# Query columns dealt to score tiles by stride, and the log sums written to their rows by transfers from 32-byte pieces

**Profile.** One profiled execution on the slowest core, in us unless ns is written; L12 is line 12 of the kernel. 1 busy time (PEld: TensorE's weight loads), 2 busy tenths in 40 slices (PEclk: granted clock), 3 DMA queues, 4 the chain that ended last, 5 costly groups with the idle time before them and its releaser, 6 DMA issues.

```text
span 339.3 us, 6269 instructions; the slowest of 8 cores (334.8 to 339.3 us)
## 1 busy us (share of the span) xinstructions
PE 322.5 (95%) x2062; PEld 212.7 (63%) x2062; DVE 268.6 (79%) x510; ACT 255.5 (75%) x396; POOL 164.6 (49%) x376
## 2 busy tenths in 40 slices
PE   7998989999999999999999989999999999999895
PEld 6877878656666566666665655756656655544662
DVE  3527785998899999889889889899999986655732
ACT  2325598778889989888887879899999985641782
POOL 4481170454673675347566446745543445452300
PEclk9997699999999999999999999999999999997999
DMA  7799708014008344530420734047040030000022
GB/s 195 176 298 251 175 11 180 4 31 109 18 9 180 72 100 97 120 85 1 96 60 1 170 79 99 15 112 177 11 93 18 16 94 4 15 2 12 1 86 102
DMA packets 14290, 28.62 MB, mean 84 GB/s; under 512 B 4370, under 2 KB 9138, under 8 KB 14130
## 3 DMA queue, kind: packets, MB, share of 16 engines
q1 hardware_dynamic: 13250, 26.92, 32.8%
q10 hardware_dynamic: 1008, 1.30, 1.4%
HBM read 6.08 MB, written 1.57 MB: 23 GB/s over the span
## 4 chain that ended last, share of the span: by engine, by line
PE 70%; DVE 11%; issue 6%; ACT 5%; DMA 4%; SPq 2%; POOL 1%; DVEq 0%; ACTq 0%; POOLq 0%
PE ps L968 12%; PE ps L930 11%; PE ps L949 11%; PE ps L996 11%; DVE neg_s L1201 5%; PE ps L869 5%; DVE attn L1220 4%; PE ps L877 4%; PE ps L786 3%; ACT neg_s L709 2%; PE ps L1060 2%; DMA q_st<-q_lo 2%; PE ps L1072 2%; PE ps L1086 2%; PE ps L1030 2%
## 5 line engine op out<-in xcount | busy, mean ns | idle before, releaser
L1220 DVE CUSTOM_DVE_ANT_0 attn<-ps,attn 128x1024 f32<-128x1024 f32 x96 | 117.1, 1220 | 28.3 <-PE ps L968 26.1
L709 ACT ACTIVATE neg_s<-neg_s,neg_max 128x1024 f32<-128x1024 f32 x96 | 110.5, 1152 | 27.8 <-DVE neg_s L1201 25.4
L1201 DVE TENSOR_SCALAR_CACHE_REDUCE neg_s<-ps 128x1024 f32<-128x1024 f32 x96 | 116.4, 1215 | 4.3 <-PE ps L930 4.3
L698 ACT ACTIVATE attn<-ps 128x1024 f32<-128x1024 f32 x96 | 97.5, 1016 | 9.5 <-PE ps L949 9.0
L564 POOL TENSOR_TENSOR crec<-csum,minus_one 128x1 f32<-128x1 f32 x96 | 52.8, 550 | 83.4 <-DVE csum L1220 83.2
L968 PE MATMUL ps<-gb_st,ga_st 96*128 96x512 f32 x192 | 70.6, 449 | 0.8 <-DVE csum L1220 0.6
L930 PE MATMUL ps<-k_st,q_st 96*128 96x512 f32 x186 | 64.7, 430 | 4.7 <-DVE neg_s L1201 3.5
L949 PE MATMUL ps<-q_st,k_st 98*128 98x512 f32 x192 | 63.0, 409 | 1.8 <-DVE csum L1220 1.5
L996 PE MATMUL ps<-attn,vc 128*32 128x256 f32 x768 | 51.8, 385 | 0.4 <-POOL vc L573 0.4
L930 PEld LDWEIGHTS ps<-k_st,q_st 96*128 96x128 f32 x186 | 31.3, 193 | 24.6 <-DVE neg_s L1201 19.8
L949 PEld LDWEIGHTS ps<-q_st,k_st 98*128 98x128 f32 x192 | 33.8, 189 | 17.7 <-ACT attn L698 8.7
(11 more groups left out here) (116 smaller groups left out, 339.0 us busy)
## 6 DMA issues: line engine op xcount, KB each, us to landing
k_st<-k_hi SPq DMA_DIRECT2D x24, 128.0 KB, 2.4
q_st<-q_hi SPq DMA_DIRECT2D x24, 128.0 KB, 2.3
ga_st<-g_hi SPq DMA_DIRECT2D x24, 128.0 KB, 2.3
gb_st<-g_hi SPq DMA_DIRECT2D x24, 128.0 KB, 2.4
k_st<-k_lo SPq DMA_DIRECT2D x12, 128.0 KB, 2.5
q_st<-q_lo SPq DMA_DIRECT2D x12, 128.0 KB, 2.5
ga_st<-g_lo SPq DMA_DIRECT2D x12, 128.0 KB, 2.3
gb_st<-g_lo SPq DMA_DIRECT2D x12, 128.0 KB, 2.3
```

The source lines that it names most:

```text
L698: act.activation(attn[:, j % RING, :], wide(st_bank(j)), ACT.Exp).then_inc(st_exp, 1)
L709: act.activation(neg_s[:, s % COPIES, :], neg_s[:, s % COPIES, :], ACT.Exp, bias=neg_max[:, s:s + 1], scale=-1.0, accum_out=row_sum[:, s:s ...
L1201: dve.tensor_scalar(neg_s[:, s % COPIES, :], wide(s_bank(s)), -1.0, 3.4e38, ALU.mult, ALU.min, accum_out=neg_max[:, s:s + 1]).then_inc(s_m ...
L1220: dve.tensor_tensor_reduce(a, wide(gg_bank(j)), a, 1.0, 1e-8, ALU.mult, ALU.add, csum[:, j:j + 1]).then_inc(a_ok, 1)
```

**Starting point.**

| what | value |
|---|---|
| time, median of 3 | 339.83 us (338.52 to 340.01) |
| the profiled execution: its time, its span | 341.07 us, 339.3 us |
| spans of the 8 cores | 334.8 to 339.3 us |
| granted TensorE clock, by core | 0.98 to 1.0 |
| TensorE products, weight loads | 322.5 us (95%), 212.7 us (63%) |
| VectorE, ScalarE, GpSimd | 268.6 us (79%), 255.5 us (75%), 164.6 us (49%) |
| chain that ended last | TensorE 70%, VectorE 11%, issue 6%, ScalarE 5%, DMA 4% |
| DMA packets, of them under 512 bytes | 14290, 4370 |

**Task.**

```python
q, k, v = split(layernorm(x) @ W_qkv)                    # 12 heads of 32 channels, n = 1024 tokens
attn = softmax(q @ k.T * scale)                           # over the keys
gw = softmax(q @ gp.T / softplus(t_param))                # 20 groups per head
attn = attn * (gw @ gw.T)
attn = attn / (attn.sum(axis=2) + 1e-08)                  # over the queries
x = x + (attn @ v) @ W_proj
x = x + gelu(layernorm(x) @ kron(c_fc_1, c_fc_2).T) @ kron(c_proj_1, c_proj_2).T
```

**Modification.** Tile t of a head now takes every eighth query, t, t+8, t+16 and so on, as the stationary operand of its scores; in head 0 it takes every fourth one of one half of the queries. Partition n of `neg_lse` then holds the log sums of eight adjacent queries (four and four in head 0). GpSimd rounds them and forms the rest, without a turn, and the transfers write from each partition a piece of 32 bytes of a row (in head 0 two transfers for each row, of 16-byte pieces). The turn on TensorE and the two instructions on VectorE are gone, as are the 12 entries of the list `SIDE`; so two early projections change banks.

```diff
--- before.py
+++ after.py
@@ -109,17 +109,17 @@
 
 SIDE = [
     ("v", 0, 0, over(0, 3)), ("g", 0, 0, (4,)), ("g", 0, 1, (5,)), ("q", 1, 0, over(6, 2)),
-    ("lse", 0, 0, (8,)), ("v", 0, 1, over(8, 3)), ("q", 1, 1, over(11, 2)), ("m", 0, 0, (13,)), ("logit", 1, 0, (14,)), ("logit", 1, 1, (16,)),
-    ("lse", 1, 0, (17,)), ("k", 1, 0, every_other(18, 2)), ("k", 1, 1, every_other(22, 2)), ("lse", 2, 0, (25,)),
-    ("v", 1, 0, every_other(26, 3)), ("g", 1, 0, (32,)), ("lse", 3, 0, (33,)), ("g", 1, 1, (34,)),
-    ("v", 1, 1, every_other(36, 3)), ("lse", 4, 0, (41,)), ("q", 2, 0, every_other(42, 2)),
-    ("q", 2, 1, every_other(46, 2)), ("lse", 5, 0, (49,)), ("k", 2, 0, every_other(50, 2)),
-    ("k", 2, 1, every_other(54, 2)), ("lse", 6, 0, (57,)), ("logit", 2, 0, (58,)), ("logit", 2, 1, (60,)),
-    ("v", 2, 0, every_other(62, 2)), ("lse", 7, 0, (65,)), ("g", 2, 0, (66,)), ("g", 2, 1, (68,)),
-    ("v", 2, 1, every_other(70, 2)), ("lse", 8, 0, (73,)),
-    ("proj", 0, 0, (74, 74)), ("proj", 0, 1, (76, 76)), ("proj", 0, 2, (78, 78)), ("proj", 0, 3, (80, 80)), ("lse", 9, 0, (81,)),
-    ("proj", 1, 4, (82, 82, 84, 84)), ("proj", 1, 5, (86, 86, 88, 88)), ("lse", 10, 0, (89,)),
-    ("proj", 1, 6, (90, 90, 92, 92)), ("proj", 1, 7, (94, 94, 96, 96)), ("lse", 11, 0, (97,)),
+    ("v", 0, 1, over(8, 3)), ("q", 1, 1, over(11, 2)), ("m", 0, 0, (13,)), ("logit", 1, 0, (14,)), ("logit", 1, 1, (16,)),
+    ("k", 1, 0, every_other(18, 2)), ("k", 1, 1, every_other(22, 2)), 
+    ("v", 1, 0, every_other(26, 3)), ("g", 1, 0, (32,)), ("g", 1, 1, (34,)),
+    ("v", 1, 1, every_other(36, 3)), ("q", 2, 0, every_other(42, 2)),
+    ("q", 2, 1, every_other(46, 2)), ("k", 2, 0, every_other(50, 2)),
+    ("k", 2, 1, every_other(54, 2)), ("logit", 2, 0, (58,)), ("logit", 2, 1, (60,)),
+    ("v", 2, 0, every_other(62, 2)), ("g", 2, 0, (66,)), ("g", 2, 1, (68,)),
+    ("v", 2, 1, every_other(70, 2)), 
+    ("proj", 0, 0, (74, 74)), ("proj", 0, 1, (76, 76)), ("proj", 0, 2, (78, 78)), ("proj", 0, 3, (80, 80)), 
+    ("proj", 1, 4, (82, 82, 84, 84)), ("proj", 1, 5, (86, 86, 88, 88)), 
+    ("proj", 1, 6, (90, 90, 92, 92)), ("proj", 1, 7, (94, 94, 96, 96)), 
     ("proj", 2, 0, (100, 100)), ("proj", 2, 1, (104, 104)),
 ]
 
@@ -158,6 +158,14 @@
 
 def gg_bank(j):
     return GG_BANK if j <= DRAIN else (GG_BANK, S_BANK, ST_BANK)[(j - DRAIN) % 3]
+
+
+def tile_columns(s):
+
+    hd, t = divmod(s, TT)
+    if hd == 0:
+        return slice(t // 4 * CH + t % 4, (t // 4 + 1) * CH, 4)
+    return slice(t, TOK, TT)
 
 
 def side_turn(what, g, part):
@@ -255,7 +263,7 @@
         neg_s = sb("neg_s", [P, COPIES, TOK])
         neg_max, row_sum = sb("neg_max", [P, TILES]), sb("row_sum", [P, TILES])
         log_sum, neg_lse = sb("log_sum", [P, TILES]), sb("neg_lse", [P, TILES])
-        lse_hi, lse_lo = sb("lse_hi", [TT, P], F32R), sb("lse_lo", [TT, P], F32R)
+        lse_hi, lse_lo = sb("lse_hi", [P, TT], F32R), sb("lse_lo", [P, TT], F32R)
         attn = sb("attn", [P, RING, TOK])
         csum, crec = sb("csum", [P, TILES]), sb("crec", [P, TILES])
         vc = sb("vc", [P, VALUES, HEAD_DIM])
@@ -305,8 +313,8 @@
         g_stacked = [sem(f"g_stacked{h}") for h in range(G_SLOTS)]
         g_exp, g_rec, g_ok = sem("g_exp"), sem("g_rec"), sem("g_ok")
 
-        s_mm, s_max, s_exp, s_log, lse_ok, lse_hi_ok = (
-            sem("s_mm"), sem("s_max"), sem("s_exp"), sem("s_log"), sem("lse_ok"), sem("lse_hi_ok"))
+        s_mm, s_max, s_exp, s_log, lse_ok, lse_hi_ok, lse_lo_ok = (
+            sem("s_mm"), sem("s_max"), sem("s_exp"), sem("s_log"), sem("lse_ok"), sem("lse_hi_ok"), sem("lse_lo_ok"))
         lse_in = [sem(f"lse_in{h}") for h in range(HG)]
         st_mm, st_exp, gg_mm, a_ok = sem("st_mm"), sem("st_exp"), sem("gg_mm"), sem("a_ok")
         c_ok, vc_ok, av_mm, av_ev = sem("c_ok"), sem("vc_ok"), sem("av_mm"), sem("av_ev")
@@ -333,6 +341,11 @@
         def freed(turn):
 
             return side_free if side_bank(turn) == SIDE_BANK else alt_free
+
+        def lse_by(hd):
+
+            g, h = divmod(hd, HG)
+            return 2 * 16 * (g + 1) + (2 * 16 if h == 0 else 0)
 
         def turns_at(s):
 
@@ -393,13 +406,15 @@
 
             def load_lse(hd):
 
-                for r, part in enumerate((lse_hi, lse_lo)):
-                    if r == 0:
-                        sp.wait_ge(lse_hi_ok, hd + 1)
+                for r, (part, done) in enumerate(((lse_hi, lse_hi_ok), (lse_lo, lse_lo_ok))):
+                    sp.wait_ge(done, hd + 1)
+                    row, part = q_st[SPLIT + r:SPLIT + r + 1, hd % HG, :].bitcast(F32), part[:, :].bitcast(F32)
+                    if hd == 0:
+                        for a in range(NC):
+                            sp.dma_start(row[:, a * CH:(a + 1) * CH].rearrange("o (n t) -> o n t", t=TT // NC),
+                                         part[:, a * TT // NC:(a + 1) * TT // NC]).then_inc(lse_in[0], 16)
                     else:
-                        wait_taken(sp, "lse", hd, 0)
-                    sp.dma_start(q_st[SPLIT + r:SPLIT + r + 1, hd % HG, :].bitcast(F32).rearrange("o (t n) -> o t n", n=P),
-                                 part[:, :].bitcast(F32)).then_inc(lse_in[hd % HG], 16)
+                        sp.dma_start(row.rearrange("o (n t) -> o n t", t=TT), part).then_inc(lse_in[hd % HG], 16)
 
             def load_attn(hd):
 
@@ -438,7 +453,7 @@
                     jobs.append((max(split_step("k", g, PIECES - 1) + 1, passed + 0.1), restack_k, hd))
                 jobs.append((max(split_step("g", g, PIECES - 1) + 1.5,
                                   TT * (hd - G_SLOTS) + TT + LAG + 0.5), stack_g, hd))
-                jobs.append((SIDE[side_turn("lse", hd, 0)][3][0] + 1.2, load_lse, hd))
+                jobs.append((TT * hd + TT + 1.3, load_lse, hd))
                 jobs.append((TT * hd + TT + LAG + AV_LAG + 0.7, load_attn, hd))
             jobs.append((side_done("m", 0, 0) + 1.3, load_last, 0))
             for _, job, hd in sorted(jobs, key=lambda j: j[0]):
@@ -555,6 +570,14 @@
                     pool.wait_ge(s_log, hd + 1)
                     pool.tensor_tensor(neg_lse[:, cols], neg_max[:, cols], log_sum[:, cols],
                                        ALU.subtract).then_inc(lse_ok, 1)
+                    pool.wait_ge(lse_ok, hd + 1)
+                    if hd > 0:
+
+                        pool.wait_ge(lse_in[(hd - 1) % HG], lse_by(hd - 1))
+                    pool.tensor_copy(lse_hi[:, :], neg_lse[:, cols]).then_inc(lse_hi_ok, 1)
+                    pool.wait_ge(lse_hi_ok, hd + 1)
+                    pool.tensor_tensor(lse_lo[:, :], neg_lse[:, cols], lse_hi[:, :].bitcast(F32),
+                                       ALU.subtract).then_inc(lse_lo_ok, 1)
                 j = s - LAG
                 if 0 <= j < TILES:
 
@@ -646,7 +669,7 @@
 
             def side(what, g, part):
                 half = slice(part * CH, (part + 1) * CH)
-                if what in ("logit", "lse"):
+                if what == "logit":
                     return
                 wait_turn(act, what, g, part)
                 turn = side_turn(what, g, part)
@@ -819,7 +842,7 @@
 
             def direct_scores(s, c):
 
-                rows, tok, keys = slice(0, HEAD_DIM), slice(s * P, (s + 1) * P), slice(c * CH, (c + 1) * CH)
+                rows, tok, keys = slice(0, HEAD_DIM), tile_columns(s), slice(c * CH, (c + 1) * CH)
                 if s == 0:
 
                     pe.wait_ge(q0_whole, 1)
@@ -908,9 +931,6 @@
                         for k in range(KC):
                             mm = pe.matmul(side_ps[:, d * KRON:(d + 1) * KRON], w_proj_t_raw[:, k, d * P:(d + 1) * P],
                                            f2_blocks[:, k, :], start=(k == 0), stop=(k == KC - 1))
-                else:
-                    pe.wait_ge(lse_ok, g + 1)
-                    mm = pe.transpose(side_ps[0:TT, 0:P], neg_lse[:, TT * g:TT * (g + 1)], ident[:, :])
                 if piece == pieces - 1:
                     mm.then_inc(side_mm, 1)
 
@@ -927,7 +947,7 @@
 
                     pe.wait_ge(s_max, s - 2)
                 for c in range(NC):
-                    mm = pe.matmul(ps[:, s_bank(s) + c, :], q_st[0:SPLIT, h, t * P:(t + 1) * P],
+                    mm = pe.matmul(ps[:, s_bank(s) + c, :], q_st[0:SPLIT, h, tile_columns(s)],
                                    k_st[0:SPLIT, h, c * CH:(c + 1) * CH], start=True, stop=True)
                 mm.then_inc(s_mm, 1)
 
@@ -939,7 +959,7 @@
                     pe.wait_ge(ones_ok, 16)
                     pe.wait_ge(s_max, FILL)
                 if m == 0:
-                    pe.wait_ge(lse_in[h], 32 * (g + 1))
+                    pe.wait_ge(lse_in[h], lse_by(hd))
 
                 if j > DRAIN + 1:
                     pe.wait_ge(a_ok, j - 1)
@@ -1181,15 +1201,6 @@
                 if what == "logit":
                     wait_turn(dve, what, g, part)
                     take_logits(part, side_bank(turn), done)
-                elif what == "lse":
```

(8 more changed lines are left out.)

**Predicted.** The prediction took the kernel as bound by a chain of waits alternating between nearly level TensorE and VectorE over 96 score tiles. It summed 339.8 - 3.9 + 0.4 = 336.3 us, range 333.5 to 344.0.

**Outcome.** Slower: a run takes 3.5% more time than it did.

The changed kernel took 352.01 us (351.59 to 352.59, 4 executions) beside 339.42 us for the kernel before (338.52 to 340.01): 1.035 times as long, 95% interval 1.031 to 1.039. It became 12.6 us slower.

The account below looks back on a forecast made before the run.

Parts of the forecast that it names:

- The turn and VectorE's two instructions save 3.9 us: Score-tile loop, once per head: removing them saves 0.2 us in half the heads, 0.45 us in the others, 3.9 us.
- GpSimd waits most of its time, so two more instructions cost nothing: Once per head: GpSimd gets two instructions of about 0.2 us, and waits most of its time; no cost was counted.
- In the fill the parts cancel, about 1 us either way: Fill: the turn and its 1.05 us wait go, head 0's four transfers delay the group weights; counted as cancelling.
- The strided loads cost nothing that shows: Score tiles' query-column loads, stepping 32 bytes (16 in head 0): likeliest no visible cost, or little of the 3.9 us.
- the rival that the prediction named: Score tiles: strided loads take 0.1 us more, showing in each of 93 tiles, 9.3 us, time near 345 us; chance 0.3.

**Why the prediction was wrong.**

Forecast were 336.3 us, a gain of 3.5, with 0.56 for faster. Measured were 352.01 for 339.42, outside the range of 333.5 to 344.0. The ratio makes this 3.5% of 339.4 us, 12.0 us (the medians differ by 12.6). The gain that was counted is nil, and the traces put the loss together from four parts: 5.3 us on a core whose clock falls after a longer wait of TensorE in the fill, 4.6 us for the strided weight loads, 1.3 us for GpSimd's added work and about 0.6 us of the fill itself, 11.8 us in all. (The fill is the stretch ahead of the first work on attn.) The times of the kernels in between agree, within some 2.2 us for each difference: with two transfers for head 0 in place of four the changed kernel lost 5.0 us less (3.0 with adjacent columns), with 128 adjacent queries for each tile, as before the change, 5.6 us less (3.7 with two transfers), and with both undone it still ran 3.3 us above the kernel before.

**The turn and VectorE's two instructions save 3.9 us: nothing.** This was the step that failed at the root. The turn's 0.20 us in the chain was read as time to be had. The chain of waits of the kernel before (core 6; L913 is the turn, L968 the group product) shows why it was not:

```profile
156.22 0.20 PE ps L913
156.42 0.47 PE ps L968 x2
...
161.76 0.66 PE ps L968 x2
```

The group product behind a turn takes 0.47 us, and the same product without a turn ahead of it 0.66 us. So the turn and the product take 0.67 us and the product alone 0.66. This holds for all eight turns between 85 and 265 us where TensorE sets the pace, on every core, and in the kernel with adjacent columns, two transfers and later rounding, where the turn is gone, the product takes 0.66 us at these places too. The timeline shows the weight load of the group product (PEld) beginning with the turn, at 156.15 us; that it is what the 0.20 us hide is read from this and was not tested by itself. The rows around the turn:

```profile
156.15 0.27 PE L913 MATMUL ps<-ident,neg_lse 128*8 128x128 f32 x1
156.15 0.30 PEld L968 LDWEIGHTS ps<-gb_st,ga_st 96*128 96x128 f32 x2
...
156.72 0.08 DVE L1201 DVE_READ_ACCUMULATOR neg_s<-ps 128x1 f32 x1
156.72 0.27 DVE L1189 CAST lse_hi<-ps 8x128 fp32r<-8x128 f32 x1
...
156.86 0.30 PEld L930 LDWEIGHTS ps<-k_st,q_st 96*128 96x128 f32 x2 [0.41 <-DVE neg_s L1201]
...
157.24 1.20 DVE L1220 CUSTOM_DVE_ANT_0 attn<-ps,attn 128x1024 f32<-128x1024 f32 x1
```

and the same place with the turn gone (the kernel with adjacent columns, two transfers and later rounding, core 4):

```profile
153.39 0.08 DVE L1210 DVE_READ_ACCUMULATOR neg_s<-ps 128x1 f32 x1
...
153.53 0.30 PEld L948 LDWEIGHTS ps<-k_st,q_st 96*128 96x128 f32 x2 [0.41 <-DVE neg_s L1210]
153.70 1.22 DVE L1229 CUSTOM_DVE_ANT_0 attn<-ps,attn 128x1024 f32<-128x1024 f32 x1 [0.22 <-PE ps L986]
```

The scores behind it wait 0.41 us for neg_s with the turn and 0.41 us without it. attn does start sooner, 0.31 us after neg_s where it was 0.52, but the next one starts later by as much: two tiles took 2.81 + 2.74 = 5.55 us with the turn and 2.60 + 2.94 = 5.54 without. Elsewhere a little was to be had: about 0.2 us, not 0.45, at the one turn where VectorE sets the pace (the two instructions at 178.9 us), and 0.4 us at the end of the last head. But the kernel without the turn had fallen 0.4 us behind by tile 20, for a reason that no run isolates (the projections' places and banks moved too), so that tile 0 to tile 95 took 247.20 us for 247.15.

**GpSimd waits most of its time, so two more instructions cost nothing: wrong by 1.3 us.** At the end of each head they stand between the wait for the logarithms and the scaled values that TensorE needs next. Moving them behind the values brought tile 0 to tile 95 from 248.51 to 247.20 us; 0.9 us of this stood at the end of the last head, where the chain of waits runs through them.

**In the fill the parts cancel, about 1 us either way: right for the direct part, and wrong by the clock.** From neg_s of tile 8 to attn of tile 0 the kernel before took 10.8 to 10.9 us on five cores and 11.8 on three, the changed kernel 11.5 to 11.6 on four and 12.1 to 12.4 on four, and the same with two transfers for head 0 10.4 to 10.6 on five and 11.3 to 11.4 on three. Like for like the two further transfers cost 1.0 us, the removal gave 0.4 back, and the whole is a loss of about 0.6. The two transfers held the group weights' transfers back, and the first group product waited 1.5 to 1.6 us, for at most 0.16 before and 0.3 to 0.7 with two transfers and the columns still strided. What was not seen at all is what this idle time set off. In the profile six of eight cores ran at half clock for most of 55 to 70 us, and eight tiles took 28.7 to 30.1 us for 24.6. Counted over all cores of all executions, in 21 of 32 core executions of the changed kernel the mean granted clock of the core was 0.978 or less, in 0 of 88 of the kernel before (a rough count: the core with the shortest fall in the profile, at 0.984, is not in it). Since the metric is the slowest core, one such core in eight is enough. Filling the wait with idle products took the count to 0 of 32, and the time from 1.035 to 1.023 times the kernel before, although the fill then was 0.9 us longer. The Trainium skill, "TensorE: Matmul & The Clock Gate", section "HAM oscillation", tells of a kernel whose waits for transfers, of 3 to 5 us, bring the throttle back; the trace agrees in kind, with a wait of 1.5 to 1.6 us.

**The strided loads cost nothing that shows: wrong, 4.6 us on a core; the rival that the prediction named, that they show, held in kind and not in size.** The load went from 189 to 324 ns (medians), 135 ns and not 96. The rival priced it at 9.3 us because it had it show once in every tile. It shows once in two: behind another product it is hidden, and behind the wait for neg_s it is bare. Weight loads of the changed kernel on core 2:

```profile
152.23 0.56 PEld L950 LDWEIGHTS ps<-k_st,q_st 96*128 96x128 f32 x2 [0.40 <-DVE neg_s L1212]
...
155.41 0.56 PEld L950 LDWEIGHTS ps<-k_st,q_st 96*128 96x128 f32 x2
```

and the two pairs of score products in its chain of waits:

```profile
152.27 0.84 PE ps L950 x2
...
155.80 0.48 PE ps L950 x2
```

With adjacent columns and two transfers (core 4) the chain has 0.71 and 0.47 us for the same two pairs. From tile 0 to tile 95 this makes 4.6 us on a core (253.08 for 248.51). By the Trainium skill, "TensorE: Matmul & The Clock Gate", section "Architectural detail", TensorE can pull weight loads ahead of running products; the 0.48 us agrees. By "SBUF — State Buffer" of the Trainium skill, on "cachelines", a line holds 16 bytes, an access that crosses to a new line pays a penalty, and a step up to four fp32 values is free. The measurement agrees with the penalty and differs from the free step: in head 0, whose step is 16 bytes, the loads took 303 ns for 182, 121 ns more, beside 135 ns more at 32 bytes.

**What stays open.** Of the 3.3 us that were left with adjacent columns and two transfers, GpSimd explains 1.3. The rest goes with the clock, which had a mean of 0.978 or less in 12 of 48 core executions there, and in 8 of 56 with GpSimd's work moved; the turn's own wait of 1.05 us is gone, and the wait for the group weights grew from at most 0.16 to between 0.3 and 1.1 us in its place. But the length of the one wait does not settle how often the clock falls: with the turn kept and four transfers the wait was 1.2 to 1.3 us and the count 3 of 24, with the turn gone, adjacent columns and four transfers 1.1 to 1.6 us and 19 of 24. Another thing goes with it: in the profile with adjacent columns and two transfers the four cores of one die had a granted clock of 0.81 from about 48 to 54 us, ahead of the group products, and the two cores that then fell to half are among them. No run separates the two. And no run took the idle products into this kernel, so that the clock is all of its 2 us is argued, not shown. Nor does any run leave the turn out and put nothing in its place.

**What to carry to other kernels.**

Before a small piece of work is counted as a gain, compare the instruction behind it with the same instruction where the piece is not there. If without the piece that instruction takes longer by the length of the piece, the piece only fills a time that something else needs anyway, and taking it out gives nothing. Where two engines run at the same pace, check the next wait of each as well: it can grow by what was saved. An engine that is idle much of the time is not a free one if the new work is put ahead of what others wait for; put it behind. And before transfers are added ahead of others in a queue, ask which product waits for these others, and whether TensorE then stands idle long enough to lose its clock, since with eight cores the slowest one is timed.

**What the runs showed of the hardware.**

- A weight load of 128 fp32 columns took 182 ns from adjacent columns (32 rows) and 303 ns at a step of 16 bytes; for 96 rows it took 189 ns, and 324 ns at a step of 32 bytes. Where another product ran before, the pair of products behind such loads took 0.48 us for 0.47; behind a wait it took 0.84 for 0.71.
- Behind 16 narrow products, two products of 512 columns with a new weight load took 0.66 us of the chain, and 0.47 us with a turn of 0.20 us between.
- Transfers of 128 pieces of 32 bytes took 1.9 to 2.0 us to landing and 0.52 to 0.61 us of issue; the eight pieces of 512 bytes before took 0.65 to 0.69 us of issue. TensorE shows no wait of 0.2 us or more for the small pieces (changed kernel, core 2); what showed was the number of transfers in one queue, about 0.6 us of issue for each.
- After 1.5 to 1.6 us in which TensorE stood idle, between busy stretches, six of eight cores were at half clock about 2 us after the wait ended, five of them until 69 to 70 us and one until 66; with products in the gap none was. Which cores fall differs from execution to execution.
- In three profiles from one chip (adjacent columns; two transfers; both) two to four cores of one die had a granted clock of 0.81 for 4 to 7 us ahead of the first group product; in the other profiles none had there.
